# Multi-head latent attention on eight cores: rotary scores of two key tiles in the two halves of TensorE's rows, and the softmax guard as one bias per head

## The diff under test

The rotary keys are stored so that of two neighbouring key tiles one lies in partitions 0 to 63 and the other in 64 to 127, and the rotary queries are copied into both halves. Two rotary matmuls of 64 rows, each in its half, stand side by side and write two PSUM banks. The scores of two steps are issued together: four content matmuls, then four rotary ones; the product with the values follows two steps behind and not one. The guard is no more a 65th row: it is the one number `-0.5 * SCALE * (max |q|^2 + max |k|^2)` of the head, in all partitions, given to the exponential as its bias. Its calculation moves from steps 15 to 28 to steps 24 to 30 and into the other `av_ps` buffer, and the squares of the keys move two steps later.

```diff
-        ropeP = at("ropeP", [65, TB], BF16, 38.53125)
+        ropeP = at("ropeP", [128, TB // 2], BF16, 38.53125)
-        qropeM = [at(f"qropeM{i}", [65, TO], BF16, 118.53125 + 2 * i) for i in range(2)]
+        qropeM = [at(f"qropeM{i}", [128, TO], BF16, 118.53125 + 2 * i) for i in range(2)]
...
-                    e.dma_start(out=qropeM[0][0:64, :], in_=qrot[0:64, :]).then_inc(d_qra, 16)
+                    for r in (0, RD):
+                        e.dma_start(out=qropeM[0][r:r + RD, :], in_=qrot[0:RD, :]).then_inc(d_qra, 16)
...
-                        if i == 16:
-                            e.wait_ge(t_kb, t + 1)
-                            e.reduce_max(grow[64:65, 9:10], av_ps[1][64:65, 128:256], axis=AX.X).then_inc(v_kg, 1)
-                            e.wait_ge(v_kg, 2 * t + 1)
-                            e.tensor_scalar(grow[64:65, 10:11], grow[64:65, 9:10], grow[64:65, 8:9], -0.5,
-                                            ALU.add, ALU.mult).then_inc(v_kg, 1)
...
-                        if i == 26 or i == 28:
-                            n = (i - 26) // 2
+                        if i == 26:
+                            e.wait_ge(t_kb, t + 1)
+                            e.reduce_max(grow[:, 9:10], av_ps[0][:, 0:128], axis=AX.X).then_inc(v_kg, 1)
+                            e.wait_ge(v_kg, t + 1)
+                            e.tensor_tensor(grow[:, 12:13], grow[:, 9:10], grow[:, 8:9], ALU.add).then_inc(v_kk, 1)
+                        if i == 28 or i == 30:
+                            n = (i - 28) // 2
                             e.wait_ge(t_qq, t * 2 + n + 1)
-                            e.wait_ge(v_kg, 2 * t + 2)
-                            if n == 0 and h >= 1:
-                                e.wait_ge(t_s, h * NST)
-                            e.tensor_scalar(qropeM[t % 2][64:65, n * 512:n * 512 + 512], av_ps[0][64:65, :], -0.5,
-                                            grow[64:65, 10:11], ALU.mult, ALU.add).then_inc(v_row, 1)
+                            e.reduce_max(grow[:, 10 + n:11 + n], av_ps[0][:], axis=AX.X).then_inc(v_qx, 1)
+                        if i == 30:
+                            e.wait_ge(v_qx, 2 * t + 2)
+                            e.tensor_tensor(grow[:, 13:14], grow[:, 10:11], grow[:, 11:12], ALU.max).then_inc(v_qm, 1)
...
+                            e.tensor_scalar(grow[:, t % 2:t % 2 + 1], grow[:, 13:14], -0.5 * SCALE, None, ALU.mult
+                                            ).then_inc(v_row, 1)
...
-                i = e.activation(ropeP[0:64, t * 128:(t + 1) * 128], krp_ps[0:64, 0:128], AF.Identity)
+                r = slice(RD * (it % 2), RD * (it % 2) + RD)
+                i = e.activation(ropeP[r, t // 2 * 128:t // 2 * 128 + 128], krp_ps[r, 0:128], AF.Identity)
...
-                        if i in (4, 6, 8, 10):
-                            j = (i - 4) // 2
+                        if i in (6, 8, 10, 12):
+                            j = (i - 6) // 2
...
-                        e.activation(PT[g % 4][:], s_ps[g % 2][:], AF.Exp, scale=SCALE).then_inc(s_exp, 1)
+                        if i == 0:
+                            e.wait_ge(v_row, h + 1)
+                        e.activation(PT[g % 4][:], s_ps[g % 2][:], AF.Exp, scale=SCALE,
+                                     bias=grow[:, h % 2:h % 2 + 1]).then_inc(s_exp, 1)
...
-                if g >= 2:
-                    e.wait_ge(s_exp, g - 1)
-                for u in range(2):
-                    k = (2 * p + u) * 128
-                    o = s_ps[g % 2][:, u * 512:u * 512 + 512]
-                    e.matmul(o, knopeT[h % 2][:, k:k + 128], qnopeT[h % 2][:, q], start=True, stop=False)
-                    i = e.matmul(o, ropeP[:, k:k + 128], qropeM[h % 2][:, q], start=False, stop=True)
-                i.then_inc(t_s, 1)
+                for gg in (g, g + 1):
+                    if gg >= 2:
+                        e.wait_ge(s_exp, gg - 1)
+                    for v in range(2):
+                        k = (2 * (gg % 16) + v) * 128
+                        e.matmul(s_ps[gg % 2][:, v * 512:v * 512 + 512], knopeT[h % 2][:, k:k + 128],
+                                 qnopeT[h % 2][:, q], start=True, stop=False)
...
+                for gg in (g, g + 1):
+                    p = gg % 16
+                    for v in range(2):
+                        r = slice(RD * v, RD * v + RD)
+                        i = e.matmul(s_ps[gg % 2][:, v * 512:v * 512 + 512], ropeP[r, p * 128:p * 128 + 128],
+                                     qropeM[h % 2][r, q], start=False, stop=True)
+                    i.then_inc(t_s, 1)
...
-                    if h >= 0:
+                    if h >= 0 and i % 2 == 0:
                         scores(h * NST + i)
...
-                        if h * NST + i >= 1:
-                            av(h * NST + i - 1)
+                    if h * NST + i >= 2 and h >= 0:
+                        av(h * NST + i - 2)
```

More of the change, by code:

```diff
@@ L80, in build_program @@
         krss = at("krss", [128, KS], F32, 2.40625)
-        NCONST = len(const_vals) + 6
+        NCONST = len(const_vals) + 5
         k_cnT = at("k_cnT", [128, KVC * TB], BF16, 2.53125)
@@ L90, in build_program @@
         h1sT = at("h1sT", [128, RC * TO], BF16, 74.53125)
-        grow = at("grow", [65, 16], F32, 207.75)
+        grow = at("grow", [128, 16], F32, 207.75)
         dgm = at("dgm", [128, 128], F32, 34.53125)
@@ L182, in build_program @@
         t_qq, v_row = sem("t_qq"), sem("v_row")
+        v_kk, v_qx, v_qm, v_gs = sem("v_kk"), sem("v_qx"), sem("v_qm"), sem("v_gs")
         t_v, s_v = sem("t_v"), sem("s_v")
@@ L254, in sync_program @@
                     e.wait_ge(t_s, h * NST)
-                    e.dma_start(out=qropeM[1][0:64, :], in_=qrot[64:128, :]).then_inc(d_qrb, 16)
+                    for r in (0, RD):
+                        e.dma_start(out=qropeM[1][r:r + RD, :], in_=qrot[RD:2 * RD, :]).then_inc(d_qrb, 16)
                 if h == 0:
-                    e.dma_start(out=qropeM[1][0:64, :], in_=qrot[64:128, :]).then_inc(d_qrb, 16)
+                    for r in (0, RD):
+                        e.dma_start(out=qropeM[1][r:r + RD, :], in_=qrot[RD:2 * RD, :]).then_inc(d_qrb, 16)
                 if 1 <= h < NH - 1:
@@ L281, in sync_program @@
                         in_=oT_st[28:30, :, :].rearrange("c p n -> p c n")).then_inc(d_ot[7], 16)
-            e.wait_ge(v_row, 2 * NH)
+            e.wait_ge(v_row, NH)
             for j in range(NJ):
@@ L378, in vector_program @@
         def vector_program(e):
-            e.memset(ropeP[64:65, :], 1.0).then_inc(v_const, 1)
             e.memset(ones_bf[:], 1.0).then_inc(v_const, 1)
@@ L386, in vector_program @@
             e.memset(kvn_bf[0][:, KVW:], 0.0).then_inc(v_const, 1)
-            e.memset(kvn_bf[1][:, KVW:], 0.0).then_inc(v_const, 1)
+            e.memset(kvn_bf[1][:, KVR:KVW], 0.0).then_inc(v_const, 1)
             e.wait_ge(v_const, NCONST)
@@ L439, in chain @@
                     e.wait_ge(t_krp, it - 1)
-                kr = kvn_bf[it % 2][:, KVR:KVW]
+                kr = kvn_bf[it % 2][:, KVR + RD * (it % 2):KVW + RD * (it % 2)]
                 e.tensor_tensor(kr, ropa[:], ropb[:], ALU.add).then_inc(v_kro, 1)
@@ L491, in vector_program @@
                     e.wait_ge(t_kr2, 1)
-                    e.reduce_max(grow[64:65, 8:9], krp_ps[64:65, 128:256], axis=AX.X).then_inc(v_kr2, 1)
+                    e.reduce_max(grow[:, 8:9], krp_ps[:, 128:256], axis=AX.X).then_inc(v_kr2, 1)
             e.wait_ge(v_kr2, 1)
@@ L568, in vector_program @@
                             e.tensor_tensor(qr[:, c], f_ps[n][:], rstdB[:, c], ALU.mult).then_inc(v_qr, 1)
-                        if i == 14:
+                        if i == 16:
                             e.wait_ge(t_ks, (t + 1) * 8)
@@ L596, in vector_program @@
                                 if t >= 2:
-                                    e.wait_ge(d_qra, 16 * (t // 2))
-                                    e.wait_ge(d_qrb, 16 * (t // 2))
+                                    e.wait_ge(d_qra, 32 * (t // 2))
+                                    e.wait_ge(d_qrb, 32 * (t // 2))
                                 e.tensor_tensor(qrot[:], qcos[:], qsin[:], ALU.add).then_inc(v_rot, 1)
-                        if i == 26 or i == 28:
-                            n = (i - 26) // 2
-                            e.wait_ge(t_qq, t * 2 + n + 1)
-                            e.wait_ge(v_kg, 2 * t + 2)
-                            if n == 0 and h >= 1:
-                                e.wait_ge(t_s, h * NST)
-                            e.tensor_scalar(qropeM[t % 2][64:65, n * 512:n * 512 + 512], av_ps[0][64:65, :], -0.5,
-                                            grow[64:65, 10:11], ALU.mult, ALU.add).then_inc(v_row, 1)
+                        if i == 26:
[5 more added lines that the diff above has]
+                            n = (i - 28) // 2
+                            e.wait_ge(t_qq, t * 2 + n + 1)
```

(65 more changed lines are left out.)

## What the kernel has to compute

```python
xn = layernorm(x)                                   # x: (2, 4096, 4096)
q_c = rmsnorm(xn @ w_qa)                            # rank 1536
q = (q_c @ w_qb) -> 32 heads of 128 (nope) + 64 (rope)
kv = xn @ w_kva                                     # 512 + 64
k_c, k_rope = rmsnorm(kv[..., :512]), rope(kv[..., 512:])   # one rotary key for all heads
k_nope, v = (k_c @ w_kvb) -> 32 heads of 128 + 128
scores = [q_nope, rope(q_rope)] . [k_nope, k_rope] * 192 ** -0.5
out = softmax(scores) @ v;  attn = out @ w_o
ffn = xn @ (U * S @ V.T).T                          # rank 1024
return x + attn + ffn
```

## The kernel as it stood

| | before |
|---|---|
| median of 3 runs | 3369.32 us |
| the profiled execution's own time | 3368.89 us |
| its span (slowest core) | 3367.4 us |
| spans of the 8 cores | 3362.7 to 3367.4 us |
| PE busy (matmuls) | 3287.0 us, 98% |
| DVE busy | 1698.5 us, 50% |
| ACT busy | 1582.0 us, 47% |
| PE's share of the chain that ended last | 91% |
| mean granted clock of TensorE, by core | 0.997 to 0.998 |

### One profiled run, no edit

The page is one execution under the profiler, slowest core; times in us unless marked ns, Lnnn a source line. Parts: engine busy times, 40 slices in busy tenths (PEclk is TensorE's granted clock), DMA queues, the critical chain, the costliest instruction groups (busy, mean ns, idle before and its releaser), DMA issues.

```text
span 3367.4 us, 58641 instructions; the slowest of 8 cores (3362.7 to 3367.4 us)
## 1 busy us (share of the span) xinstructions
PE 3287.0 (98%) x20568; PEld 1746.1 (52%) x20889; DVE 1698.5 (50%) x2165; ACT 1582.0 (47%) x2004; POOL 135.1 (4%) x183
## 2 busy tenths in 40 slices
PE   5999999999999999999999999999999999999999
PEld 4888644455455455554554555555545544444444
DVE  1444712056666666666766666667666664000000
ACT  0111100067676767776767667767777673000000
POOL 1000000000000000000000000000000000000000
PEclk9999999999999999999999999999999999999999
DMA  9956064212011210210112102101201128567661
GB/s 154 167 104 103 16 98 75 40 17 31 12 20 15 28 20 12 27 23 12 20 20 23 20 14 29 20 12 20 30 13 20 26 78 171 125 132 145 147 133 57
DMA packets 164200, 187.76 MB, mean 56 GB/s; under 512 B 107216, under 2 KB 130000, under 8 KB 157008
## 3 DMA queue, kind: packets, MB, share of 16 engines
q0 software_dynamic: 131760, 130.17, 27.4%
q1 hardware_dynamic: 32160, 53.83, 5.4%
HBM read 285.29 MB, written 24.64 MB: 92 GB/s over the span
## 4 chain that ended last, share of the span: by engine, by line
PE 91%; DVE 4%; issue 3%; DMA 1%; ACT 1%; POOL 0%; another core or an unknown queue 0%; DVEq 0%; ACTq 0%; POOLq 0%
PE sps L1032 13%; PE avps L878 12%; PE sps L862 12%; PE sps L861 12%; PE fps L796 8%; PE fps L911 6%; PE fps L954 6%; PE fps L922 5%; PE sps L739 3%; PE sps L738 3%; PE sps L1040 3%; PE fps L935 2%; DVE acc L529 2%; PE fps L740 2%; DMA X<-xb 1%
## 5 line engine op out<-in xcount | busy, mean ns | idle before, releaser
L724 ACT ACTIVATE PT<-sps 128x1024 bf16<-128x1024 f32 x1024 | 1047.2, 1023 | 587.3 <-PE sps L862 520.5
L529 DVE TENSOR_TENSOR acc<-acc,PT 128x1024 f32<-128x1024 f32 x896 | 1097.6, 1225 | 432.9 <-ACT PT L724 418.6
L862 PE MATMUL sps<-qropeM,ropeP 65*128 65x512 bf16 x2048 | 778.3, 380 | 2.1
L861 PE MATMUL sps<-qnopeT,knopeT 128*128 128x512 bf16 x2010 | 761.4, 379 | 0.2
L878 PE MATMUL avps<-PT,V1h 128*128 128x512 bf16 x1922 | 581.0, 378 | 17.4 <-ACT PT L724 5.3
L954 PEld LDWEIGHTS fps<-wkvb,k_cnT 128*128 128x128 bf16 x4096 | 270.9, 97 | 121.2 <-issue 0.7
L738 PE MATMUL sps<-w_kva_bf,X 128*128 128x290 bf16 x1024 | 295.6, 289 | 34.8 <-DMA X<-xb 28.6
L862 PEld LDWEIGHTS sps<-qropeM,ropeP 65*128 65x128 bf16 x2048 | 199.8, 98 | 245.1
L861 PEld LDWEIGHTS sps<-qnopeT,knopeT 128*128 128x128 bf16 x2048 | 200.5, 98 | 242.4 <-issue 0.2
L954 PE MATMUL fps<-wkvb,k_cnT 128*128 128x128 bf16 x4096 | 310.8, 219 | 0.6 <-ACT V1h L716 0.6
L739 PE MATMUL sps<-w_kva_bf,X 128*128 128x290 bf16 x1024 | 298.2, 291 | 0.0
(11 more groups left out here) (132 smaller groups left out, 2474.4 us busy)
## 6 DMA issues: line engine op xcount, KB each, us to landing
X<-xb POOLq DMA_DIRECT2D x15, 2048.0 KB, 23.9
wo<-w_o POOLq DMA_DIRECT2D x7, 4096.0 KB, 30.4
wcol<-wcols POOLq DMA_DIRECT2D x20, 1024.0 KB, 8.3
xres<-x SPq DMA_DIRECT2D x64, 256.0 KB, 3.8
out<-stage SPq DMA_DIRECT2D x64, 256.0 KB, 3.2
wqn<-w_qb POOLq DMA_DIRECT2D x32, 384.0 KB, 7.3
wkvb<-w_kvb POOLq DMA_DIRECT2D x32, 256.0 KB, 5.3
uT<-uT POOLq DMA_DIRECT2D x8, 1024.0 KB, 35.6
```

The costliest lines, as they stand in the source:

```text
L529: e.tensor_tensor(a[:], a[:], PT[g % 4][:], ALU.add).then_inc(v_add, 1)
L724: e.activation(PT[g % 4][:], s_ps[g % 2][:], AF.Exp, scale=SCALE).then_inc(s_exp, 1)
L861: e.matmul(o, knopeT[h % 2][:, k:k + 128], qnopeT[h % 2][:, q], start=True, stop=False)
L862: i = e.matmul(o, ropeP[:, k:k + 128], qropeM[h % 2][:, q], start=False, stop=True)
```

## On the chip

Faster: a run takes 1.3% less time than it did.

The kernel became faster by 1.3%: the ratio to the time before is 0.9866, with a 95% interval of 0.9848 to 0.9884. The profiled execution took 3322.95 us against 3368.89 us before, a gain of 46 us.

The account below looks back on a forecast made before the run. TensorE was taken to bound the kernel where the change acts. From 3369 us, 222 us came off for paired rotary matmuls, 82 us were added for row changes and 37 us for the two-step chain: 3266 us, range 3170 to 3385.

Parts of the forecast that it names:

- faster by over 2%: Whole kernel: the outcome given chance 0.62, against 0.25 for within 2% and 0.13 for slower by over 2%.
- the exponential keeps its length: In the two-step chain over two score buffers: each exponential was taken at 1.023 us, the length before the change.
- The halves run side by side and save 222 us: Attention stretch: rotary matmuls run in pairs, so half of 2048 cost nothing, 1024 x 0.217 = 222 us saved.
- Each change between full and half rows costs half of 0.16 us, 82 us in all: Around 512 rotary groups: 1024 changes let earlier matmuls run out, at most 164 us; half taken, 82 us added.
- In the value part TensorE still leads: Value part: the exponential chain takes 3.1 us for two steps against 3.5 us before, so TensorE sets the pace.
- 3.1 us for two steps where TensorE has little else, 37 us in all: Steps 12 to 15 of odd heads and last head: 2.6 us becomes 3.1, 48 double steps lose some 37 us.

## Review

### Why the prediction was wrong

The forecast was 3266 us, a gain of 103 us, within 3170 to 3385. The measured gain is 46 us: right in direction and inside the range, but less than half as large as forecast, and 1.3% where faster by over 2% had got 0.62. Of the 57 us that are missing, 35 are waits of TensorE for exponentials (72 us in place of 37), 14 the changes between full and half rows (96 in place of 82) and 8 the pairs (214 in place of 222).

**The main cause: TensorE now waits for exponentials.** Two steps' scores are issued together over two score buffers, so the second half of the next group (its content matmuls for the second step) cannot start before both exponentials are done, and these cannot start before the rotary matmuls of this group. TensorE's waits in the attention stretch rose from 41 to 113 us, that is by 72 us, where the forecast had 37. With exponentials of half the width the waits fell to 31 us, and cores at the same clock ended 80 to 85 us earlier. With scores issued one step at a time they were about 33 us, although the exponentials were as long. Two steps of the forecast failed here, and each is judged below: that the exponential keeps its length, and that TensorE still leads in the value part of a head, its second half, where TensorE also makes the next head's values. A double step below is two steps whose scores are issued together. Where TensorE has much else to do, the change makes it 0.24 us shorter; that is called the full gain.

**"The halves run side by side and save 222 us": right.** The rotary pairs start 3 to 4 ns apart and the saving is 214 us. With the rotary matmuls put over all 128 rows and nothing else changed, the saving is gone (0.4 us) and the kernel is 1.2% slower than before. The Trainium skill, page "TensorE: Matmul & The Clock Gate", section "Why this matters for your kernels", gives at most 4 ns between the starts of matmuls in distinct row groups; the trace agrees, with 3 and 4 ns.

**"Each change between full and half rows costs half of 0.16 us, 82 us in all": right in kind, slightly low.** The half was a guess between nothing and the whole, and it came near. A change costs 0.095 us on entry and 0.092 us on return (starts 0.311 and 0.308 us apart against 0.216), 96 us for 1024 changes. With all rows used, both excesses vanish; with 1024 groups instead of 512, the entries alone cost 98 us. The Trainium skill, page "TensorEngine Tiling (Array Packing)", section "Key Properties", says that a change of the tiling mode drains the array. The trace agrees that there is a cost at each change. How far the array empties it does not show: 0.09 us is less than the 0.16 us by which a matmul outlasts the distance of starts, but the ends of matmuls in the profile are modelled.

**"In the value part TensorE still leads": this step failed.** The chain from one group's rotary matmuls over its two exponentials to the next group's had been put at 3.1 us, compared with the 3.5 us that two steps took before, and found shorter, so nothing was booked for this part. Eight double steps of the value part should have gained 0.24 us each, 1.9 us a head; they gained 0.8 us in odd heads and 1.0 in even ones. Over 31 heads that is about 32 us that the forecast counted and the kernel does not have. The gain itself brings TensorE's work in such a double step down to 3.26 us, and the chain lasts 3.39 us, as the last head shows: it is the longer of the two. With the bias taken away the chain is 3.21 us, just the shorter one, and the value parts are short by 16 us instead of 32. These 16 us go with ScalarE's other work there: in the trace the logarithm, the reciprocal and value evictions, 0.6 us each, stand in front of the exponentials in its queue. That they and nothing else make up the 16 us is argued from the trace; no run moved them.

**"3.1 us for two steps where TensorE has little else, 37 us in all": the chain was right, its length was not, and the total fits by luck.** The last head's double step came to 3.39 us, and the head lost 5.3 us. In the even heads the last double step of the part without rotary projections went from 3.09 to 4.33 us, since the squares of the queries, 1.05 us, stand between its two exponentials in ScalarE's queue, while the one before it gained 0.17. Against the full gain these places cost 34 us. What the forecast lacks lies outside them, in the value parts (32 us) and in the rest of the heads (about 10).

**The longer exponential was not foreseen, and is worth 31 us.** The sum took 1.023 us for it from the trace of before; with a bias column read from SBUF it takes 1.110 us. With the bias taken away and nothing else changed it was 1.021 us again, the kernel took 3292.28 us, 2.4% less than before, and the waits fell by 32 us, about half of that in the value parts. That is nearly the whole excess of waits over the forecast: with exponentials of the length that it took, they rose by 41 us against its 37. The Trainium skill, page "ScalarE: Activation LUTs", section "What ACT_TABLE_LOAD costs", gives about 93 ns for each operand of an activation that is a column and not an immediate; the trace has 87 to 89 ns. The column costs this because of the grouping: with single steps the exponentials were as long (1.114 us), and TensorE's waits were no longer than before. Single steps without the bias were not run.

**Was the grouping then a mistake?** No: single steps with half rows gave a ratio of 0.9929 to before, against 0.9866 with the grouping. Grouping spares 512 groups at about 0.2 us, some 105 us, and pays about 80 us in waits (113 against 33).

The whole, in the attention stretch: -214 for the pairs, +96 for the changes of rows, +72 for waits, which is -46 of the -48 us measured there. Whether the remaining 41 us of additional waits, with the short exponentials, would vanish with a third score buffer or another order of ScalarE's queue is not shown: neither was tried.

### What to carry to other kernels

Matmuls that use at most 64 rows can run two at a time, but in a stream of full-row matmuls each excursion to half rows costs its two changes, here 0.19 us against 0.216 us saved per pair; so a single pair gains only some 0.02 us, and several pairs should share one excursion. Grouping steps to get there lengthens the loop through the consumer: compare that loop, with everything that stands in the consumer's queue in each part of a head, and not its mean busy share, with the work that the producer has left after the gain. Moving a per-row term from the matmul's contraction to the activation's bias column is not free either: it made each activation 0.087 us longer.

### What the runs showed of the hardware that had not been expected

- A bias column made an exponential of 128x1024 take 1.110 us in place of 1.021 to 1.023 us, whether the scores of two steps were grouped (mean 1.110) or not (1.114).
- Entering half rows costs 0.095 us and leaving them 0.092 us, in place of up to 0.16 us each. After a group of a single pair the return cost 0.103 us (0.319 us between starts).
- Rotary pairs in the halves follow each other at 0.226 us, against 0.216 us for matmuls of full rows.
